# Token-wise work on 28 tiles of 128 tokens in place of 32 batches of 112, with new tables of steps

### What does this kernel compute?

```python
def attention(x, latents, shift, scale, ...):   # x: context 32x375x256, latents: 32x112x256
    xn, ln = layernorm(x, ln1_w, ln1_b), layernorm(latents, ln2_w, ln2_b)
    q = ln @ Wq                                  # 16 heads of 64
    k, v = jnp.split(xn @ Wkv, 2, axis=-1)
    q = q * (1.0 + scale[:, None, :, None]) + shift[:, None, :, None]
    qk = jnp.einsum('bihd,bjhd->bhij', q, k) * DIM_HEAD ** -0.5
    attn = jax.nn.softmax(qk, axis=-1)
    return jnp.einsum('bhij,bjhd->bihd', attn, v).reshape(b, -1, INNER) @ Wout   # 1024 -> 256

def bitlinear(x, w, b):                          # per token: rmsnorm, int8 rounding; weights -1, 0, 1
    return jnp.einsum('bsd,fd->bsf', act_quant(rmsnorm(x)), weight_quant(w)) + b

x = x + tanh(g_xattn[0]) * attention(ctx_1024, _layernorm(x), fside, fside, ...)
h = bitlinear(_layernorm(x), w1, b1)             # 256 -> 1024
x = x + tanh(g_ffn[0]) * bitlinear(gelu(h), w2, b2)   # 1024 -> 256
```

### What was edited?

The steps behind the OO transposes run on tiles of 128 tokens that cross batches: 3584 tokens are 28 tiles. The split output of the attention (`ot_h`, `ot_l`) goes to a ring of 7 x 128 columns in the space of the weights' staging tile, and WO of tile t waits for the batch in which the tile's last token lies. Of eight rounds seven hold token steps (`sequence` drops the round b with b % 8 == 0). `x1_b2` is a ring of four tiles. Every engine has a list for the opening rounds (`FIRST`), in which the preparation of the weights is now a set of named steps, and a new periodic list (`ORDER`). The loads of the opening are issued in another order. The small operations of the two layernorms are merged into common tiles, and the sum of the absolute weights uses a work bank. `CAST_ACT` is empty, so the step PH stays on VectorE. The diff, cut (the other lists of `FIRST`, declarations and semaphore names are left out, and the changes of tile shapes from SQ = 112 to P = 128):

```diff
 PAIRS = H // 2
-SLOTS = PAIRS
 PBUF = 4
 WORK_BANKS = 4
...
-PE_ORDER = [
-    ("S0", 0), ("A5", -1), ("V01", 0), ("V02", 0), ("OO0", -1), ("S1", 0), ("A6", -1), ("K0", 1),
-    ("Q1", 0), ("K1", 1), ("S2", 0), ("A7", -1), ("XT", -2), ("V10", 0), ("K2", 1), ("ZX", 1),
-    ("S3", 0), ("A0", 0), ("F0", -2), ("V11", 0), ("K3", 1), ("OO1", -1), ("S4", 0), ("A1", 0),
-    ("F1", -2), ("K4", 1), ("V12", 0), ("HT", -3), ("S5", 0), ("A2", 0), ("WO", -1), ("F2", -3),
-    ("S6", 0), ("A3", 0), ("Q0", 1), ("K5", 1), ("Z0", 2), ("S7", 0), ("A4", 0), ("Z1", 2),
-    ("K6", 1), ("K7", 1), ("V00", 1),
-]
-
-ACT_ORDER = [
...
-def sequence(order):
-
-    return [(name, it + off) for it in range(FIRST, LAST + 1) for name, off in order if 0 <= it + off < B]
+NT = B * SQ // P
+RING = 7 * P
+CAST_ACT = ()
...
+ORDER["PE"] = [
+    ("Z1", 1), ("K7", 0), ("K6", 0), ("A4", -1), ("S0", 0), ("V01", 0), ("V02", 0), ("A5", -1),
+    ("V00", 0), ("S1", 0), ("K0", 1), ("Q1", 0), ("OO0", -1), ("A6", -1), ("XT", -2), ("S2", 0),
+    ("K1", 1), ("A7", -1), ("V10", 0), ("K2", 1), ("S3", 0), ("ZX", 1), ("K3", 1), ("F0", -2),
+    ("V11", 0), ("OO1", -1), ("S4", 0), ("K4", 1), ("F1", -2), ("A0", 0), ("V12", 0), ("S5", 0),
+    ("Q0", 1), ("HT", -3), ("A1", 0), ("WO", -1), ("S6", 0), ("F2", -3), ("A2", 0), ("K5", 1),
+    ("A3", 0), ("S7", 0), ("Z0", 2),
+]
+FIRST["PE"] = [
+    ("Z1", 0), ("ZX", 0), ("Z0", 0), ("K1", 0), ("K3", 0), ("Q0", 0), ("K2", 0), ("K4", 0),
+    ("K0", 0), ("K6", 0), ("K5", 0), ("K7", 0), ("Z0", 1), ("S0", 0), ("Z1", 1), ("V00", 0),
+    ("V02", 0), ("S1", 0), ("V01", 0), ("Q1", 0), ("S2", 0), ("K0", 1), ("K1", 1), ("ZX", 1),
...
+ORDER["ACT"] = [
+    ("XR", -2), ("HR", -3), ("E0", 0), ("VH01", 0), ("VH02", 0), ("VH00", 0), ("KH0", 1), ("E1", 0),
+    ("OH0", -1), ("QF1", 0), ("KH1", 1), ("E2", 0), ("VH10", 0), ("KH2", 1), ("ZXF", 1), ("KH3", 1),
+    ("E3", 0), ("OH1", -1), ("VH11", 0), ("KH4", 1), ("E4", 0), ("GE", -2), ("VH12", 0), ("E5", 0),
+    ("QF0", 1), ("E6", 0), ("KH5", 1), ("SQ", -2), ("ZF0", 2), ("ZF1", 2), ("E7", 0), ("KH7", 1),
+    ("KH6", 1),
+]
...
+ORDER["DVE"] = [
+    ("VL01", 0), ("VL02", 0), ("M1", 0), ("VL00", 0), ("BB", 2), ("KL0", 1), ("BS", 2), ("OT0", -1),
+    ("M2", 0), ("PH1", 0), ("KL1", 1), ("XTE", -2), ("PH2", 0), ("VL10", 0), ("KL2", 1), ("M3", 0),
+    ("N1", -1), ("KL3", 1), ("HE0", -2), ("M4", 0), ("VL11", 0), ("HE1", -2), ("OT1", -1), ("KL4", 1),
+    ("PH3", 0), ("M5", 0), ("PH4", 0), ("HTE", -3), ("HMX", -2), ("VL12", 0), ("PH5", 0), ("X1", -1),
+    ("M6", 0), ("XST", -1), ("YE", -3), ("N0", 0), ("KL5", 1), ("M7", 0), ("PH6", 0), ("SC1", -1),
+    ("SC2", -2), ("PH7", 0), ("M0", 1), ("KL7", 1), ("KL6", 1), ("BA", 3), ("PH0", 1),
+]
...
+FIRST["DVE"] = [
+    ("BA", 0), ("BB", 0), ("BS", 0), ("WKL", 0), ("WQL", 0), ("KL1", 0), ("BA", 1), ("BB", 1),
+    ("BS", 1), ("KL3", 0), ("KL2", 0), ("KL4", 0), ("WVL", 0), ("KL0", 0), ("KL7", 0), ("KL6", 0),
+    ("KL5", 0), ("M0", 0), ("PH0", 0), ("AS0", 0), ("M1", 0), ("VL00", 0), ("BA", 2), ("VL02", 0),
...
+ORDER["POOL"] = [
+    ("QS0", 0), ("RM2", -3), ("ZS0", 1), ("PL6", -1), ("ZS1", 1), ("XQ", -2), ("PL7", -1), ("PL0", 0),
+    ("HQ", -3), ("LNA", 2), ("QS1", 0), ("PL1", 0), ("PL2", 0), ("LNW", 2), ("ZXS", 1), ("PL3", 0),
+    ("PL4", 0), ("XB", -1), ("PL5", 0), ("RM1", -1),
+]
...
+ORDER["SP"] = [
+    ("T7", 0), ("T0", 1), ("T1", 1), ("T2", 1), ("T3", 1), ("T4", 1), ("LD", 4), ("ST", -2),
+    ("T5", 1), ("T6", 1), ("RS", 1),
+]
...
+START, END = -4, B + 3
+TOKEN_STEPS = ("WO", "XT", "HT", "F0", "F1", "F2", "XR", "GE", "SQ", "HR", "X1", "XST", "SC1", "XTE", "HE0", "HE1", "HMX", "SC2",
+               "HTE", "YE", "RM1", "XQ", "XB", "RM2", "HQ", "RS", "ST", "XD", "HD")
+
+
+def sequence(engine):
+
+    done = set(FIRST[engine])
+    steps = FIRST[engine] + [(name, it + off) for it in range(START, END) for name, off in ORDER[engine]
+                             if 0 <= it + off < B and (name, it + off) not in done]
+    return [(name, b - b // 8 - 1 if name in TOKEN_STEPS else b) for name, b in steps if b % 8 or name not in TOKEN_STEPS]
+
+
+def last_batch(t):
+
+    return (t * P + P - 1) // SQ
+
+
+def columns(b):
+
+    return slice(b * SQ % RING, b * SQ % RING + SQ)
+
+
+def last_user(b):
+
+    return [((b - 7) * SQ - 1) // P] if b >= 8 else []
 
 
 BANK, USE = {}, {}
-for n, job in enumerate(j for j in sequence(PE_ORDER) if j[0][0] not in 'SA'):
+for n, job in enumerate(j for j in sequence("PE") if j[0] == "SUM" or j[0][0] not in "SA"):
     BANK[job], USE[job] = n % WORK_BANKS, n // WORK_BANKS + 1
-HI_COUNT = {s: n + 1 for n, s in enumerate(s for s in sequence(ACT_ORDER) if s[0][0:2] in ("KH", "VH"))}
+HI_COUNT = {s: n + 1 for n, s in enumerate(s for s in sequence("ACT") if s[0][0:2] in ("KH", "VH"))}
+Q_COUNT = {(s[1], int(s[0][2])): n + 1 for n, s in enumerate(s for s in sequence("POOL") if s[0][0:2] == "QS")}
+CAST_COUNT = {(b, p): sum((i in CAST_ACT) == (p in CAST_ACT) for i in range(PAIRS)) * b
+              + sum((i in CAST_ACT) == (p in CAST_ACT) for i in range(p + 1)) for b in range(B) for p in range(PAIRS)}
...
-        x1_b2 = stage[0:SQ, 0:B * D]
+        RC = IC * RING // 2
+        ot_h, ot_l = (stage[:, RC * i:RC * (i + 1)].bitcast(F16).rearrange("p (c q) -> p c q", c=IC) for i in range(2))
+        x1_b2 = stage[:, 2 * RC:2 * RC + 4 * D].rearrange("p (s d) -> p s d", s=4)
+        hid_r, hid = (stage[:, 8 * INNER + FF * i:8 * INNER + FF * (i + 1)] for i in range(2))
         wkv_h, wkv_l = sb("wkv_h", [P, KC, 2 * INNER], F16), sb("wkv_l", [P, KC, 2 * INNER], F16)
...
         def _(sp):
             sp.dma_start(ctx_in[:], ctx[0].rearrange("(t p) d -> p t d", p=TP)).then_inc(ctx_loaded, 16)
             sp.dma_start(x_in[:], x[0]).then_inc(x_loaded, 16)
+            wkv_v = wkv.rearrange("(k p) n -> p k n", p=P)
+            sp.dma_start(wkv_f[:, :, 0:INNER], wkv_v[:, :, 0:INNER]).then_inc(wk_in, 16)
             for dst, src in ((lnw1, ln1w), (lnb1, ln1b), (lnw2, ln2w), (lnb2, ln2b)):
                 sp.dma_start(dst[:], src).then_inc(ln_in, 16)
-            wkv_v = wkv.rearrange("(k p) n -> p k n", p=P)
-            sp.dma_start(wkv_f[:, :, 0:INNER], wkv_v[:, :, 0:INNER]).then_inc(wk_in, 16)
-            sp.dma_start(gates[:, 0:1], g_x.partition_broadcast(P)).then_inc(small_in, 16)
-            sp.dma_start(gates[:, 1:2], g_f.partition_broadcast(P)).then_inc(small_in, 16)
+            sp.dma_start(wq_f, wq.rearrange("(k p) n -> p k n", p=P)).then_inc(wq_in, 16)
             for r in range(2):
                 sp.dma_start(side[DH * r:DH * (r + 1)].rearrange("p b c -> p (b c)"),
-                             fside[r:r + 1, :].partition_broadcast(DH)).then_inc(small_in, 16)
-            sp.dma_start(b1_row[:], b1.partition_broadcast(SQ)).then_inc(small_in, 16)
-            sp.dma_start(b2_row[:], b2.partition_broadcast(SQ)).then_inc(small_in, 16)
-            sp.dma_start(wq_f, wq.rearrange("(k p) n -> p k n", p=P)).then_inc(wq_in, 16)
+                             fside[r:r + 1, :].partition_broadcast(DH)).then_inc(side_in, 16)
             sp.dma_start(wkv_f[:, :, INNER:2 * INNER], wkv_v[:, :, INNER:2 * INNER]).then_inc(wv_in, 16)
...
                                        pn[p % PBUF][:].rearrange("p a h k -> p (a h k)")).then_inc(turned[p % PBUF], 16)
-            def load_residual(b):
-                if b > 0:
-                    sp.wait_ge(evacuated[BANK["WO", b - 1]], USE["WO", b - 1])
-                sp.dma_start(x_res[:], x[b]).then_inc(res_loaded, 16)
-
-            def store(b):
-                sp.wait_ge(evacuated[BANK["F2", b]], USE["F2", b])
-                sp.dma_start(out[b], y[:]).then_inc(y_stored, 16)
-
-            for name, b in sequence(SP_ORDER):
+
+            def load_residual(t):
+                if t > 0:
+                    sp.wait_ge(evacuated[BANK["WO", t - 1]], USE["WO", t - 1])
+                sp.dma_start(x_res[:], x_rows[t * P:(t + 1) * P, :]).then_inc(res_loaded, 16)
+
+            def store(t):
+                sp.wait_ge(evacuated[BANK["F2", t]], USE["F2", t])
+                sp.dma_start(out_rows[t * P:(t + 1) * P, :], y[:]).then_inc(y_stored, 16)
+
+            for name, b in sequence("SP"):
...
-            def layernorm_apply(b):
-
+            def layernorm_scales(b):
                 pool.wait_ge(ctx_stats, b + 1)
-                g.tensor_tensor(ctx_rs[:], ctx_ve[:], minus_half[0:TP, 0:TT], ALU.pow)
-                g.tensor_tensor(x_rs[:], x_ve[:], minus_half[0:SQ, 0:1], ALU.pow)
+                g.tensor_tensor(ln_rs[0:TP, :], ln_ve[0:TP, :], minus_half[0:TP, :], ALU.pow)
                 pool.drain()
-                g.tensor_tensor(ctx_nb[:], ctx_nm[:], ctx_rs[:], ALU.mult)
-                g.tensor_tensor(x_nb[:], x_nm[:], x_rs[:], ALU.mult)
+                g.tensor_tensor(ln_nb[0:TP, :], ln_nm[0:TP, :], ln_rs[0:TP, :], ALU.mult).then_inc(ln_ready, 1)
...
                 if name == "XB":
+                    if b >= 4:
```

(115 more changed lines are left out.)

208 lines of the change are left out of this document (113 added, 95 removed), and 49 rows, old and new, of tables (ACT_ORDER, CAST_ACT, DVE_ORDER, POOL_ORDER).

### What did one profiled run look like?

How to read it: one execution, slowest core, us unless ns; L and a number is a source line. 1 busy time by engine, 2 the same in 40 slices (tenths; PEclk the granted TensorE clock), 3 DMA queues, 4 the chain that set the end, 5 groups by cost and what they waited for, 6 DMA issues and landing times.

```text
span 1235.6 us, 32509 instructions
## 1 busy us (share of the span) xinstructions
PE 1131.4 (92%) x12354; PEld 768.6 (62%) x12354; DVE 1044.9 (85%) x2224; ACT 855.1 (69%) x1638; POOL 875.2 (71%) x1049
## 2 busy tenths in 40 slices
PE   2778999999999999999999999999999999999964
PEld 1455666666666666667666666766666666666643
DVE  2578898888888898888898888889888888998874
ACT  3455677777777677777777777777777777777742
POOL 4556787777777877777787777778777777877551
PEclk9899999999999999999999999999999999999986
DMA  8245554565555556554646565565655655464440
GB/s 255 44 89 85 99 87 99 102 102 95 109 93 96 91 103 102 97 110 90 104 85 103 100 102 105 93 106 88 100 101 103 98 103 94 87 104 90 85 89 11
DMA packets 381304, 120.48 MB, mean 98 GB/s; under 512 B 354976, under 2 KB 380016, under 8 KB 381152
## 3 DMA queue, kind: packets, MB, share of 16 engines
q1 hardware_dynamic: 381152, 118.42, 53.4%
HBM read 26.63 MB, written 3.67 MB: 25 GB/s over the span
## 4 chain that ended last, share of the span: by engine, by line
PE 44%; DVE 21%; ACT 11%; issue 10%; DVEq 6%; DMA 5%; POOL 3%; POOLq 1%; ACTq 0%
PE work L634 10%; PE work L636 9%; PE work L635 9%; PE ps_s L653 6%; DVE neg_max L561 5%; DMA pt<-pn 4%; DVE pn L568 4%; ACT prob L418 4%; PE ps_o L634 3%; ACT L418 2%; ACT k_h L376 2%; ACT hid_g L428 2%; DVEq L531 2%; DVE k_l L498 2%; PE ps_o L635 2%
## 5 line engine op out<-in xcount | busy, mean ns | idle before, releaser
L271 POOL TENSOR_TENSOR pn<-prob,pn 112x750 f16<-112x750 f32 x256 | 400.3, 1564 | 109.7 <-DVE pn L568 108.6
L418 ACT ACTIVATE prob<-ps_s,neg_max 112x375 f32<-112x375 f32 x512 | 266.0, 571 | 267.8 <-DVE neg_max L561 267.4
L561 DVE TENSOR_REDUCE neg_max<-ps_s 112x2 f32<-112x750 f32 x256 | 238.6, 932 | 17.1 <-PE ps_s L653 17.0
L568 DVE CAST pn<-prob 112x750 f16<-112x750 f32 x256 | 174.6, 682 | 67.0 <-ACT prob L418 66.8
L634 PE MATMUL work<-z,wkv_h 128*128 128x375 f16 x512 | 168.3, 329 | 37.2 <-DVE k_l L498 33.7
L634 PEld LDWEIGHTS ps_o<-v_h,pt 128*128 128x128 f16 (+1 forms) x1536 | 139.7, 97 | 87.9 <-issue 63.9
L634 PE MATMUL ps_o<-v_h,pt 128*128 128x65 f16 (+1 forms) x1536 | 171.8, 197 | 15.7 <-DMA pt<-pn 15.6
L635 PE MATMUL ps_o<-v_l,pt 128*128 128x65 f16 (+1 forms) x1536 | 169.8, 194 | 0.0
L636 PE MATMUL ps_o<-v_h,pt 128*128 128x65 f16 (+1 forms) x1536 | 168.5, 194 | 0.0
L636 PE MATMUL work<-z,wkv_l 128*128 128x375 f16 x512 | 167.1, 326 | 0.0
L635 PE MATMUL work<-z,wkv_h 128*128 128x375 f16 x512 | 166.8, 326 | 0.0
(11 more groups left out here) (131 smaller groups left out, 2924.2 us busy)
## 6 DMA issues: line engine op xcount, KB each, us to landing
ctx_in<-in_ctx SPq DMA_DIRECT2D x32, 375.0 KB
pt<-pn SPq DMA_TRANSPOSE x256, 3.5
x_in<-in_x SPq DMA_DIRECT2D x32, 112.0 KB, 5.7
x_res<-in_x SPq DMA_DIRECT2D x32, 112.0 KB, 2.2
out<-y SPq DMA_DIRECT2D x32, 112.0 KB, 2.6
stage<-in_wkv SPq DMA_DIRECT2D x2, 1024.0 KB, 9.5
stage<-in_w SPq DMA_DIRECT2D x2, 1024.0 KB, 12.2
stage<-in_wq SPq DMA_DIRECT2D x1, 1024.0 KB, 9.3
```

The lines of the kernel that those rows point to most:

```text
L271: g.tensor_tensor(pn[p % PBUF][:, 1, :, 0:SK], prob[:, p % 2], pn[p % PBUF][:, 0, :, 0:SK], ALU.subtract).then_inc(p_lo, 1)
L418: i = a.activation(prob[:, p % 2, h, :], ps_s[0:SQ, h, 0:SK], ACT.Exp, bias=neg_max[:, h:h + 1])
L561: v.tensor_reduce(neg_max[:], ps_s[0:SQ, :, 0:SK], X, ALU.max, negate=True).then_inc(max_ready, 1)
L568: v.tensor_copy(pn[p % PBUF][:, 0, :, 0:SK], prob[:, p % 2]).then_inc(p_hi, 1)
```

### How long did it take before?

| | us |
|---|---|
| median of 3 runs | 1238.8 (1238.38 to 1241.94) |
| the profiled execution's own time | 1237.77 |
| its span | 1235.6 |
| PE busy | 1131.4 (92%) |
| DVE busy | 1044.9 (85%) |
| POOL busy | 875.2 (71%) |
| ACT busy | 855.1 (69%) |

### Did it help?

New time over old: 0.9549, so faster.

The changed kernel takes 1183.1 us (median of 4 runs, 1181.5 to 1186.4), against 1238.6 before (the 1238.8 of the table further up, with one run more): 55.5 us less, ratio 0.9549, 95% interval [0.9522, 0.9577].

A forecast was written before the change was run, and what follows sets the result against it. The prediction took TensorE to bound the kernel and summed 1238.8 - 20 (tiles) - 6 (opening) + 2 (new tables) = 1215 us, range 1203 to 1229.

The forecast's parts named there:

- TensorE bounds the steady rounds: Between 400 and 700 us TensorE was taken as full, busy 290.7 of 300 us, with VectorE next at 266.4.
- Four tiles fewer give 20 us, all on the path: Behind the attention, 28 token tiles instead of 32 batches save TensorE 4 x 5.1 = 20 us, all on the path.
- The new tables give back 2 us: New tables crowd token steps into seven of eight rounds and shift who waits for whom, costing 2 us.
- The opening gives 6 us: Loading key weights ahead of small vectors and an own order of first rounds save an estimated 6 us of TensorE's early idling.
- The end stays: TensorE's idle 19.3 of the last 35.6 us is one chain through the last token tile and stays.
- The strongest way to slower: Every batch waits 1 us more on VectorE or a transpose, 32 us in all, giving 1251 us; slower had chance 0.07.

### Why was the prediction wrong?

The main cause of the 55.5 us is the order of the steps, not the smaller number of tiles. Taken one after the other, from the kernel before: the tiles of 128 alone (with the merged small operations of the layernorm), 1237.4 to 1231.4 us, 6.0 us; the new periodic tables on top, to 1203.7, 27.7 us; the own opening with its order of loads on top, to 1183.1, 20.6 us. Other orders share these out differently: under the old tables the new opening gives 9.4 us (1231.4 to 1222.0), and with the new opening and the 28 tiles kept, the old tables cost 39 us (1222.0), of which some belongs to a badly fitting handover. The new order without any tile of 128, and with one small operation of VectorE written in another way, took 1192.1 us against 1237.8 before: 45.7 us with all 32 batches of token work. The forecast had 20 us for the tiles, 6 for the opening and -2 for the tables.

**TensorE bounds the steady rounds: the step that failed.** The forecast took 290.7 busy of 300 us for a full engine. With the new tables and opening, 32 batches of 112 and that one VectorE operation no longer held up, TensorE was busy 299.5 of 300 us, in rounds of 34.7 us against 35.7 before. The 3% of idle time were the sign of another loop. Of the chain of waits that ended last the kernel before had 44% on TensorE, 21% on VectorE and 11% on ScalarE. With the tiles alone TensorE's part fell to 25%, and the chain ran through GpSimd's subtractions and its normalisation of the context, ScalarE's Gelu between two table loads of 1.28 us, and VectorE's casts and row maxima. Taking Gelu's table away there gave 14.3 us (1231.4 to 1217.1) and put 64% of the chain on TensorE; under the new tables the same edit gave nothing (1183.1 to 1184.0). So with the tiles in, the old order closed a loop through the other engines, and the new order takes ScalarE's table loads off the path. Without Gelu's table but on 32 batches the old order was not run. The page ScalarE: Activation LUTs of the Trainium skill gives, under What ACT_TABLE_LOAD costs, about 1283 ns for a table load, whatever the set; this case's traces agree, 1283 ns in every kernel. The same place adds a drain of about 1380 ns to each switch of the set; the trace differs, as the two loads around Gelu start 0.02 us behind the operation ahead of them, and Gelu 0.02 us behind its load.

**Four tiles fewer give 20 us, all on the path: wrong in worth, right in price.** A tile costs TensorE 2.8 + 2.3 = 5.1 us, before and after alike. But under the old tables the 28 rounds from batch 3 to 31 took 1001.3 us with the tiles and 1002.8 without: the saved work became idle time. The whole was 6.0 us. Under the new tables, with the same small operation written anew in both kernels so that neither was held up, 28 tiles took 1179.7 and 32 batches 1192.1 us, 12.4 us apart. In the 28 steady rounds they are only 2.2 us apart (973.2 and 975.4); 6.3 us lie ahead of batch 3, where the kernel with 32 batches has one output projection more. Full rounds take 35.2 us with 28 tiles and 34.7 with 32 batches, which takes back most of what the rounds without token steps give. In the kernel with 28 tiles more of VectorE's casts ran long beside GpSimd (1.38 us in place of 0.57 in one; all 256 together 222.5 us against 200.4). That this sets the longer rounds fits, but is not shown.

**The new tables give back 2 us: wrong in sign.** It was a number with no row behind it. They gave 27.7 us on top of the tiles. The sign stood in the rows of before: 22.3 us of waits for a bank of work behind k_l, which the forecast named and then left as they were. With the tiles alone TensorE's waits from 165 to 1120 us were 37.1 us, and with the new tables on top 10.0, which is 27.1 less and nearly the whole gain; the wait for k_l fell from 17.5 to 2.3 us, that for the transposed probabilities from 12.4 to 1.9.

**The opening gives 6 us: right in sign, mis-sized.** It gave 20.6 us on top of the new tables. The first row maximum of batch 0 starts at 35.3 us with it and at 47.1 with the old opening; by batch 3 the lead is 18.6 us, and the rounds from there are alike. The loads themselves had little part up to the first key product, which starts at 20.8 us with the new opening and at 19.9 with the old. The wait of GpSimd for the tanh of the gates was not the cause either: with the scaling of the gates moved two batches later, the time was 1205.4 us against 1203.7. What of the order of the opening carries the gain is not settled; in the trace the old opening has VectorE 8.2 us in front of the third context's load, ahead of the last keys, and the new opening puts this load's statistics behind the first two row maxima. TensorE's clock has a part in it, too: with the old opening the granted clock is 0.80 in the mean from 25 to 50 us and 0.87 from 100 to 140, where TensorE is busy 16.0 and 32.5 us, and with the new one 0.93 and 1.00, at 21.2 and 37.9 us. Busy time times what is missing to 1.00 is 7.4 us in these stretches of the old opening and 1.5 of the new one; that is an estimate of the longer work, and how much of it lies on the path is not shown.

**The end stays: right.** From the last batch's first maximum to the end it was 68.9 us before and 67.2 after.

**The strongest way to slower** was a wait of 1 us more in every round. It didn't come in the changed kernel, but it came in its neighbour: with the tiles undone under the new tables the rounds took 36.0 us. There qs, the scale of the int8 rounding with one element per partition, took 1.54 us in the median where it takes 0.16 in the kernel before, because it waited for a subtraction of GpSimd. With a tensor_scalar in its place the time fell from 1223.5 to 1192.1 us. The 40 us by which undoing the tiles made the kernel slower are thus mostly this hold and not the tiles' work. The page SBUF — State Buffer of the Trainium skill has it, under Who interferes with whom, that a VectorE instruction with two SBUF inputs contends with a GpSimd instruction that reads SBUF, and, under Summary: rules for kernel authors, that the second one to issue fully blocks until the first finishes. The traces agree: the operation with two tensors from SBUF starts 0.03 us behind GpSimd's subtraction and ends with it, and the tensor_scalar on the same data, started 0.02 us behind one, takes 0.21 us.

### What carries over to other kernels?

An engine that is busy 97% of a steady round need not be the bound: read the chain of waits over one round, and price a cut in its work only if the chain lies on it. Where every engine has a fixed order of steps, the order can be worth more than the work (here 27.7 us for the periodic tables against 6.0 for the tiles), and a waiting time that repeats every round is the place to look for it. When two versions of a change differ by far more than the work between them, look for one small operation whose duration jumped.

### What did the runs show of the hardware?

- A scalar_tensor_tensor on 112x1 elements, both tensors in SBUF, took 0.16 us at its shortest and 1.54 us in the median of the kernel in which GpSimd's subtraction of 112x750 had mostly started just ahead of it. That kernel has two such scales in each of its 32 batches, the other 0.61 us in the median; replacing both saved 31.4 us of 1223.5.
- A TensorE matmul of 128x375 took 0.32 us at 26.5 us of the kernel with the old opening and 0.52 at 31.2 us, right behind an idle time of 4.07 us, in a stretch whose mean granted clock was 0.80, between the levels of 1.2 and 2.4 GHz.
- Casts of VectorE from float32 to float16 on 112x750 took 0.53 us at the shortest and up to 1.97 us; one that met the same subtraction took 1.38 us and ended 0.41 us after it.
- With 32 batches under the new tables and the scale written as a tensor_scalar, TensorE was busy 299.5 of 300 us at a granted clock of 1.00.
